# Rotary half of a two-branch attention kernel: score tiles 0 and 1, their exponentials and their normalising put in front of the query projection, its swaps and its sine product

## The chip, the cores and the metric

The kernel runs on one core of a Trainium2 chip. The metric is the device time of the whole program in microseconds, as the median of several executions; lower is better. One further execution is taken by the hardware profiler, and its trace gives the rows shown here. Engine names in it: PE is TensorE's matrix multiplication and PEld its weight load, DVE is VectorE, ACT is ScalarE, POOL is GpSimd, SP is SyncE, which issues DMAs.

## The reference, cut to what matters

```
xn  = layernorm(x)                                  # x: 2 x 512 x 256
out = x + attention(xn; 16 heads of 128, biases)    # the second half of the kernel
        + rotary_block(xn)
rotary_block(h):
    r = rmsnorm(h)
    q, k, v = r@wq (16 heads), r@wk (4), r@wv (4)
    q = q*cos + rotate_half(q)*sin ;  k likewise
    p = softmax(causal(q@k.T / sqrt(128)))          # per head and batch, 512 x 512
    y = h + (p@v)@wo
    return y + top-4-of-32 experts(rmsnorm(y)) + shared expert
```

All is float32. Large products are split into a high and a low float32r part and run as three matmul passes.

## The kernel before, in words

There are 64 units, one for each head and batch row of an attention: units 0 to 31 belong to the rotary attention (HALF = 32), 32 to 63 to the other one, which also carries the experts as guests. A program of steps n = -2 to 63 is written out by hand, and each engine has its own `step(n, it)` with its own list of operations; semaphores hold the engines together. In the rotary half (n up to 29) step n does the following for the next unit, n + 1, and the one after it.

TensorE: the query projection of unit n + 2 (`project(chs[0])`, six passes into a bank `j`, `zb` or `ob`), score tiles 0 and 1 of unit n + 1 (`scores`, L1071; tile 0 is a plain float32 product of 128 x 128 at L1084, tiles 1 to 3 are three passes each at L943, 256, 384 and 512 columns wide), where there is one a turn of the other branch's rows (`over_from`, kind XN), the last two transpositions of unit n's probabilities, score tiles 2 and 3, two halves of an output projection (`ob`; the first of them ahead of the transpositions if n % 4 is 0 or 1), the weighted values of unit n (`attend`), a key or value projection or a turn of values (`chs[1:2]`, in three steps of four), and the first eight transpositions of unit n + 1 (`turn_probs`, L1090). Those wait for all four normalised tiles of unit n + 1.

VectorE adds the mask to a score tile and takes its negated maximum (`mask_scores`, L1601, which also frees the score bank), inverts the sums (`invert`, L1607), takes the low halves of transposed probabilities (`probs_lo`, L1616), multiplies the projected query by the cosine (`chunk`, L1648), adds the sine part (`rope_sum`, L1694), and does the accumulations. ScalarE swaps the halves of the projected query (`chunk_a`, L1328 and L1329), takes the exponentials (`exp`, L1288), copies the high halves of transposed probabilities (`probs_hi`, L1303) and of the rotated query (`chunk_b`, L1418). POOL multiplies the swapped query by the sine (`q_sin`, L837), normalises the four tiles (`normalise`, L739), takes the low half of the rotated query (`q_lo`, L843) and splits weights (L723, L727). Score tile 0 of the unit after waits for that low half.

By n % 4: 0 projects a key at its end; 1 carries that key's swap and cosine product and projects a value; 2 adds the key's rotary sum and turns the value; 3 evicts it. VectorE's list has the cosine product of the query first if n % 4 is 0 or 2, and behind the inversion of tile 2 if it is 1 or 3. In every step the inversions of tiles 0 and 1 stand behind the mask of tile 2.

Of the kernel before, what the change touches and what calls it, by code (L numbers as in the profile page):

```python
# [5 lines left out]
def attention_pair_moe_kernel(  # L6
# [45 lines left out]
    HALF = NH * B  # L52
# [171 lines left out]
    with ctx:  # L224
# [403 lines left out]
        def _(pool):  # L628
# [103 lines left out]
            def normalise(n, it, tiles=range(TB)):  # L732
                if -1 <= n < UNITS - 1 and n not in ACT_NORMS:
                    u = n + 1
                    for i in tiles:

                        until_apart(pool, r_done, TB * u + i + 1, it, TB * GS)
                        piece = pr[:, u % 2, P_OFF[i]:P_OFF[i] + (i + 1) * P]
                        pool.tensor_scalar(piece, piece, rinv[:, u % 2, i:i + 1], 1.0,  # L739
                                           ALU.mult, ALU.mult).then_inc(p_norm, 1)  # L740
# [90 lines left out]
            def q_sin(n, it):  # L831

                for kind, v, *_ in chunks_of(n):
                    if kind == "Qrope":

                        until(pool, sw_done[kind], v + 1, it, ROT_W[kind])
                        pool.tensor_tensor(swapped[kind], swapped[kind], sinT, ALU.mult).then_inc(rp_sin[kind], 1)  # L837
# [8 lines left out]
            def step(n, it):  # L846

                first_jobs = [j for j in jobs_of(n) if j[0] == "KV" and j[1] > GA]
                landed = pairs_of(n - 1)
                landed = [r for r in landed if r >= SHARED]  # L850
                if landed:
                    scatter_y(landed[0], 0)
                for job in first_jobs:
                    weights(job, it)
                weigh_choice(n)
                if n >= 0:
                    q_sin(n, it)
                    if landed:
                        scatter_y(landed[0], 1)
                    normalise(n, it, range(2))  # L860
                    if landed:
                        scatter_y(landed[1], 0)
                    normalise(n, it, range(2, TB))
                    if landed:
                        scatter_y(landed[1], 1)
                    q_lo(n, it)
                if n in (HALF, HALF + 2):
                    second_power((n - HALF) // 2)
                if n in MERGED:
                    merge(MERGED[n])  # L870
                triangle(n)
                send_rows(n, 0)
                for job in jobs_of(n)[1 if n == -2 else len(first_jobs):]:
                    if n == -2 and job[0] == "Q3":
                        pool.wait_ge(rope_in, 16)
                        q_sin(n, it)
                        first_powers(1)
                        q_sin(n + 1, it)
                    weights(job, it)
                send_rows(n, 1)  # L880
                name_choice(n)
                sum_choice(n)
                if n == -1:
                    normalise(n, it, range(TB - 1))
                    normal_power()
                if n in (HALF - 2, HALF - 1):
                    pool.wait_ge(bc_in, 32)
                    pool.wait_ge(ln_step, LN["xn", NT - 1])
                    half, b = NT // 2, n - (HALF - 2)
                    tiles = accB[:, b * half:(b + 1) * half, :]  # L890
                    pool.tensor_tensor(tiles, tiles, bO_t[:, :].unsqueeze(1).to_broadcast([P, half, D]),
                                       ALU.add).then_inc(bias_added, 1)
# [19 lines left out]
        def _(pe):  # L912
# [158 lines left out]
            def scores(u, i, it):  # L1071

                until(pe, s_free, TB * u + i + 1, it, TB * GS)
                if i == 0:
                    if u < HALF:
                        until(pe, rp_lo["Qrope"], u + 1, it, ROT_W["Qrope"])
                        if u % 4 == 0:
                            until(pe, rp_lo["Krope"], u // 4 + 1, it, ROT_W["Krope"])
                    else:
                        kept(pe, ("K", u))  # L1080
                ks = u // 4 % 2 if u < HALF else u % 2
                width = (i + 1) * P
                if i == 0:
                    m = pe.matmul(bS[0][:, 0:P], q_first(u), k_first(ks), start=True, stop=True)  # L1084
                else:
                    m = mm3(bS[i % 2][:, 0:width], lambda p: qT[:, u % 2, p, (i - 1) * P:i * P],
                            lambda p: kT[:, ks, p, 0:width], True, True)
                m.then_inc(s_mm, 1)
# [67 lines left out]
            def step(n, it):  # L1156
                chs = chunks_of(n) if n < UNITS else []
                if n < 0:
                    for ch in chs:
                        project(ch, it)  # L1160
                    if n == -1:
                        pe.wait_ge(x_lo, KD)
                        for i in range(TB):
                            scores(0, i, it)
                        pe.wait_ge(cx_ev, 1)
                        project(("Qrope", 2), it)
                        turn_xr(1)
                        for c in range(2):
                            turn_probs(0, c, it)
                    return  # L1170
                nxt = n + 1 < UNITS
                rotary = n + 2 < HALF
                if rotary and n:
                    project(chs[0], it)
                if nxt:
                    scores(n + 1, 0, it)
                    scores(n + 1, 1, it)
                if rotary:
                    for ch in over_from(n):
                        project(ch, it)  # L1180
                if not rotary:
                    guests(n, 1)
                    for ch in over_from(n):
                        project(ch, it)
                    guests(n, 2)
                    if n == UNITS - 1:
                        last_unit()
                        return
                    out_project(n, 0, it)
                    out_project(n, 1, it)  # L1190
                    turn_probs(n, 2, it)
                    if nxt:
                        scores(n + 1, 2, it)
                    guests(n, 3)
                    if nxt:
                        scores(n + 1, 3, it)
                    guests(n, 4)
                    for ch in chs[:2]:
                        project(ch, it)
                    attend(n, it)  # L1200
                    if n == UNITS - 2:
                        out_project(n + 1, 0, it)
                        out_project(n + 1, 1, it)
                    guests(n, 5)
                    if nxt:
                        turn_probs(n + 1, 0, it)
                    guests(n, 6)
                    if nxt:
                        turn_probs(n + 1, 1, it)
                    return  # L1210
                o_first = n % 4 < 2
                if o_first and 2 <= n:
                    out_project(n, 0, it)
                turn_probs(n, 2, it)
                scores(n + 1, 2, it)
                scores(n + 1, 3, it)
                if not o_first and 2 <= n:
                    out_project(n, 0, it)
                if 2 <= n:
                    out_project(n, 1, it)  # L1220
                if n == 0:
                    pe.wait_ge(x_lo, B * KD)
                attend(n, it)
                for ch in chs[1:2]:
                    project(ch, it)
                turn_probs(n + 1, 0, it)
                turn_probs(n + 1, 1, it)
# [21 lines left out]
        def _(act):  # L1249
# [171 lines left out]
            def step(n, it):  # L1421
# [21 lines left out]
                rotary = n + 2 < HALF  # L1443
                if not rotary:
# [36 lines left out]
                        kept(act, ("O", FINAL[SQUARED[n][0]]))  # L1481
                        squares(SQUARED[n])
                    return
                chunk_a(chs[0], it)
                exp(n + 1, 0, it)
                exp(n + 1, 1, it)
                probs_hi(n, 2, it)
                for ch in over_from(n):
                    chunk_a(ch, it)
# [20 lines left out]
        def _(ve):  # L1510
# [211 lines left out]
            def step(n, it):  # L1722
# [81 lines left out]
                    return  # L1804
                k_product, k_last = behind(n, 1, "Krope"), behind(n, 2, "Krope")
                v_last = behind(n, 1, "Vx")
                if not k_product and not v_last:
                    chunk(chs[0], it)
                mask_scores(n + 1, 2, it)
                invert(n + 1, 0, it)  # L1810
                invert(n + 1, 1, it)
# [8 lines left out]
                    chunk(ch, it)  # L1820
                normal_row(n, 0)
                invert(n + 1, 2, it)
                if k_product or v_last:
                    chunk(chs[0], it)
                for ch in k_last:
                    rope_sum(ch, it)
                invert(n + 1, 3, it)
# [250 lines left out]
```

## Time and profile before

| what | value |
|---|---|
| three executions | 750.94, 752.22, 752.93 us; median 752.22 us |
| the profiled execution: span from first to last instruction | 749.6 us, 2.6 us below that median (its time outside the span is not recorded) |
| rotary steps n = 1 to 29 in it | 33.92 to 287.5 us |
| busy: PE, DVE, ACT, POOL | 731.4 (98%), 572.2 (76%), 514.3 (69%), 491.7 (66%) us |
| mean granted TensorE clock | 0.999 of full speed |

A row of the timeline has the start in us from the span's start, the length in us, engine, line, operation, what it writes and reads, the count of instructions merged into the row, and in brackets the idle time of the engine before it and what ended it. Matmuls are pipelined, and their ends are modelled, so a busy TensorE can hide short waits; the chain of waits and the starts of rows are safer.

### The profile page before, as it was taken

To read this page: it belongs to the slowest core of one execution; us is meant where nothing else is said; L and a number is where in the kernel's file an instruction comes from. 1 tells how busy PE (TensorE), PEld (TensorE's weight loads), DVE (VectorE), ACT (ScalarE), POOL (GpSimd) and SP (SyncE) were. 2 spreads that over 40 slices of the span, in tenths; PEclk is the share of its full clock that TensorE was granted. 3 is DMA by queue.
4 is the path that set the end of the run, shared out by engine and by line. 5 is a ranking of instruction groups with operands and counts; after the bars stand their busy time and mean duration, and the time that the engine had idled before them with its cause. 6 is when DMAs were issued, how large, how long until landed. Compare 5 with 4: busy or idle time off the path is not lost.

```text
span 749.6 us, 14683 instructions
## 1 busy us (share of the span) xinstructions
PE 731.4 (98%) x4700; PEld 657.1 (88%) x4700; DVE 572.2 (76%) x1732; ACT 514.3 (69%) x1274; POOL 491.7 (66%) x559
## 2 busy tenths in 40 slices
PE   7889999999999999999999998999999999999997
PEld 4779898888888888899888897999999998999996
DVE  6888979797978887776788675677767766777675
ACT  4777777787777876677547666666667666676762
POOL 5767777777767776436486755557565865766555
PEclk9999999999999999999999999999999999999999
DMA  6001000000111399100111534476877877567735
GB/s 200 17 7 36 15 22 15 21 17 21 42 31 29 113 310 270 35 15 16 43 29 51 150 124 126 101 171 158 212 182 170 197 180 165 143 150 168 152 36 168
DMA packets 102724, 76.99 MB, mean 103 GB/s; under 512 B 6950, under 2 KB 101498, under 8 KB 102650
## 3 DMA queue, kind: packets, MB, share of 16 engines
q1 hardware_dynamic: 91890, 63.41, 29.6%
q0 software_dynamic: 10608, 12.61, 10.5%
q8 instruction: 38, 0.62, 0.4%
q14 instruction: 36, 0.29, 0.1%
q10 hardware_dynamic: 152, 0.06, 0.1%
HBM read 51.36 MB, written 24.69 MB: 101 GB/s over the span
## 4 chain that ended last, share of the span: by engine, by line
PE 69%; DVE 10%; ACT 8%; POOL 5%; DMA 4%; issue 3%; ACTq 0%; DVEq 0%; POOLq 0%
PE j L943 20%; PE zb L943 10%; PE ob L943 10%; PE s L943 9%; PE t L1102 8%; POOL probs L739 4%; DMA moe_sum_dram<-late,slot_tokens 3%; DVE probs L1601 2%; PE j L1047 2%; ACT probs L1288 2%; DVE probsT L1616 2%; DVE rope_sum L1648 1%; PE s L1084 1%; PE zb L1047 1%; PE ob L1047 1%
## 5 line engine op out<-in xcount | busy, mean ns | idle before, releaser
L739 POOL TENSOR_SCALAR probs<-probs,inv_sum 128x256 f32<-128x256 f32 (+1 forms) x235 | 143.4, 625 | 136.2 <-DVE inv_sum L1607 130.5
L1288 ACT ACTIVATE probs<-probs,neg_max 128x128 f32<-128x128 f32 (+3 forms) x256 | 143.1, 559 | 99.7 <-DVE neg_max L1601 97.6
L943 PE MATMUL s<-k_heads,q_heads 128*128 128x256 f32 (+2 forms) x576 | 137.8, 360 | 1.2 <-DVE neg_max L1601 1.0
L1601 DVE CUSTOM_DVE_ANT_0 probs<-s,mask 128x128 f32<-128x128 f32 (+3 forms) x256 | 120.4, 484 | 15.9 <-PE s L943 10.1
L828 POOL DMA_INDIRECT moe_sum_dram<-late,slot_tokens x63 | 103.0, 1635 | 26.1 <-ACT late L1376 14.1
L1616 DVE TENSOR_TENSOR probsT<-t,probsT 128x384 fp32r<-128x384 f32 x191 | 100.6, 547 | 15.1 <-ACT probsT L1303 14.8
L1303 ACT ACTIVATE probsT<-t 128x384 fp32r<-128x384 f32 x191 | 90.1, 489 | 18.3 <-PE t L1102 18.0
L1102 PE MATMUL t<-ident,probs 128*128 128x128 f32 x638 | 94.4, 275 | 3.4 <-POOL probs L739 1.7
L943 PEld LDWEIGHTS s<-k_heads,q_heads 128*128 128x128 f32 x576 | 90.7, 189 | 6.0 <-DVE neg_max L1601 2.1
L1102 PEld LDWEIGHTS t<-ident,probs 128*128 128x128 f32 x638 | 72.9, 141 | 11.6 <-POOL probs L739 7.7
L943 PE MATMUL zb<-probsT,v_heads 128*128 128x512 f32 (+2 forms) x351 | 69.2, 341 | 1.4 <-DVE probsT L1616 0.6
L943 PEld LDWEIGHTS zb<-probsT,v_heads 128*128 128x128 f32 x351 | 59.8, 188 | 9.3 <-issue 1.6
L837 POOL TENSOR_TENSOR rope_swapped<-rope_swapped,rope 128x512 f32<-128x512 f32 x32 | 41.9, 1310 | 38.7 <-ACT rope_swapped L1329 38.7
L943 PE MATMUL ob<-w_o,zT 128*128 128x256 f32 x408 | 56.8, 283 | 0.0
L943 PEld LDWEIGHTS ob<-w_o,zT 128*128 128x128 f32 x408 | 54.0, 189 | 2.6
L1607 DVE RECIPROCAL inv_sum<-row_sum 128x1 f32<-128x1 f32 x256 | 35.9, 156 | 26.2 <-ACT probs L1288 26.2
L943 PE MATMUL j<-xrT,w_qk 128*128 128x512 f32 x192 | 52.4, 408 | 0.3 <-DVE rope_sum L1648 0.3
L1288 ACT ACTIVATION_READ_ACCUMULATOR probs<-probs,neg_max 128x1 f32 x256 | 47.9, 187 | 0.0
L943 PE MATMUL j<-xnT,w_qk 128*128 128x512 f32 x174 | 44.1, 395 | 0.0
L750 POOL DMA_INDIRECT x_slots_dram<-late,dest x32 | 31.3, 979 | 17.6 <-issue 8.1
L943 PEld LDWEIGHTS j<-xrT,w_qk 128*128 128x128 f32 x192 | 33.9, 189 | 6.5 <-DVE rope_sum L1648 0.7
L843 POOL TENSOR_TENSOR q_heads<-rope_sum,q_heads 128x384 fp32r<-128x384 f32 x30 | 37.0, 1232 | 3.4 <-PE j L943 1.2
(295 smaller groups left out, 1656.5 us busy)
## 6 DMA issues: line engine op xcount, KB each, us to landing
x_slots_dram<-mask SPq DMA_DIRECT2D x1, 8480.0 KB, 40.0
late<-x_slots_dram SPq DMA_DIRECT2D x32, 265.0 KB, 4.6
late<-in_L_ffn_weg_dram SPq DMA_DIRECT2D x63, 128.0 KB
late<-in_L_ffn_weu_dram SPq DMA_DIRECT2D x63, 128.0 KB
late<-in_L_ffn_wed_dram SPq DMA_DIRECT2D x63, 128.0 KB
moe_sum_dram<-mask SPq DMA_DIRECT2D x2, 1152.0 KB, 7.1
raw_qk<-in_L_ffn_wq_dram SPq DMA_DIRECT2D x16, 128.0 KB, 2.5
raw_o<-in_L_ffn_wo_dram SPq DMA_DIRECT2D x8, 256.0 KB, 2.7
```

The lines of the kernel that those rows point to most:

```text
L739: pool.tensor_scalar(piece, piece, rinv[:, u % 2, i:i + 1], 1.0, ALU.mult, ALU.mult).then_inc(p_norm, 1)
L750: pool.indirect_dma_start(out=x_slots[:, :], out_offset=bass.IndirectOffsetOnAxis(ap=idx[:, t, k:k + 1], axis=0), in_=x2r[:, t, :], in_off ...
L828: pool.indirect_dma_start(out=moe_sum[j][:, :], out_offset=bass.IndirectOffsetOnAxis(ap=ids[:, r % 4, j:j + 1], axis=0), in_=yb[:, r % 2, ...
L837: pool.tensor_tensor(swapped[kind], swapped[kind], sinT, ALU.mult).then_inc(rp_sin[kind], 1)
L843: pool.tensor_tensor(qT[:, v % 2, 1], rot_sum((kind, v))[:, P:S], qT[:, v % 2, 0].bitcast(f32), ALU.subtract).then_inc(rp_lo[kind], 1)
L943: m = pe.matmul(dst, lhs(a), rhs(b), start=first and i == 0, stop=last_ and i == 2, skip_group_check=skip)
L1102: m = pe.transpose(turn_bank(u, c)[:, (j - lo_) * P:(j - lo_ + 1) * P], pr[:, u % 2, P_OFF[qt] + kt * P:P_OFF[qt] + (kt + 1) * P], ident[: ...
L1288: act.activation(piece, piece, ACT.Exp, bias=nmax[:, u % 2, i:i + 1], scale=-1.0, accum_out=rsum[:, u % 2, i:i + 1]).then_inc(e_done, 1)
L1303: act.activation(pT[:, 0, (first - 1) * P:(b - 1) * P], turn_bank(u, c)[:, (first - a) * P:(b - a) * P], ACT.Copy).then_inc(pt_hi, 1)
L1601: ve.tensor_tensor_reduce(pr[:, u % 2, P_OFF[i]:P_OFF[i] + width], bS[i % 2][:, 0:width], mask_t[:, S - width:S], INV_SCALE, BIG, ALU.add, ...
L1607: ve.reciprocal(rinv[:, u % 2, i:i + 1], rsum[:, u % 2, i:i + 1]).then_inc(r_done, 1)
L1616: ve.tensor_tensor(pT[:, 1, cs], turn_bank(u, c)[:, (first - a) * P:(b - a) * P], pT[:, 0, cs].bitcast(f32), ALU.subtract).then_inc(pt_lo, 1)
```

## The change

Within the steps n = 1 to 29 TensorE computes score tiles 0 and 1 of unit n + 1 before it projects the query of unit n + 2. ScalarE takes the exponentials of these two tiles before it swaps the projected query; POOL normalises the two tiles before it multiplies by the sine. VectorE takes the cosine product always behind the inversion of tile 2, where it had it first if n % 4 was 0 or 2. Step 0 keeps its order on ScalarE and POOL.

```diff
 POOL step(n, it)
                 if n >= 0:
-                    q_sin(n, it)
+                    early = 0 < n < HALF - 2
+                    if not early:
+                        q_sin(n, it)
                     if landed:
                         scatter_y(landed[0], 1)
                     normalise(n, it, range(2))
+                    if early:
+                        q_sin(n, it)
                     if landed:
                         scatter_y(landed[1], 0)
                     normalise(n, it, range(2, TB))
 TensorE step(n, it)
-                if rotary and n:
-                    project(chs[0], it)
                 if nxt:
                     scores(n + 1, 0, it)
                     scores(n + 1, 1, it)
+                if rotary and n:
+                    project(chs[0], it)
 ScalarE step(n, it)
-                chunk_a(chs[0], it)
-                exp(n + 1, 0, it)
-                exp(n + 1, 1, it)
+                if n:
+                    exp(n + 1, 0, it)
+                    exp(n + 1, 1, it)
+                    chunk_a(chs[0], it)
+                else:
+                    chunk_a(chs[0], it)
+                    exp(n + 1, 0, it)
+                    exp(n + 1, 1, it)
                 probs_hi(n, 2, it)
 VectorE step(n, it)
-                if not k_product and not v_last:
-                    chunk(chs[0], it)
                 mask_scores(n + 1, 2, it)
                 invert(n + 1, 0, it)
                 invert(n + 1, 1, it)
...
                 invert(n + 1, 2, it)
-                if k_product or v_last:
-                    chunk(chs[0], it)
+                chunk(chs[0], it)
```

## Rows read from the trace of the kernel before

**Rows 1.** The page: shares by engine of the chain that ended last.
```profile
PE 69%; DVE 10%; ACT 8%; POOL 5%; DMA 4%; issue 3%; ACTq 0%; DVEq 0%; POOLq 0%
```
**Rows 2.** Busy time by stage: stretch, length, engines' busy us, granted clock, DMA.
```profile
24.00:28.00 4.00, 2.56 (x18) 2.02 (x18) 3.77 (x11) 3.44 (x8) 2.48 (x3) 1.00 0.00 0
```
**Rows 3.** Waits from 30 to 288: who waited for whom, total us, times, longest.
```profile
POOL rope_swapped L837 <- ACT rope_swapped L1329: 34.8, 28, 2.8
...
POOL probs L739 <- DVE inv_sum L1607: 20.7, 43, 2.1
...
PEld t L1102 <- POOL probs L739: 7.2, 14, 1.6
```
**Rows 4.** Chain of waits, 28 to 150: start, us, what.
```profile
106.53 1.41 PE j L943 x6
...
113.40 1.20 POOL probs L739
...
115.73 1.41 PE j L943 x6
...
122.99 1.09 PE t L1102 x8
124.08 1.41 PE j L943 x6
...
130.98 1.05 PE t L1102 x8
132.02 1.41 PE j L943 x6
...
140.10 0.87 PE t L1102 x8
140.98 1.41 PE j L943 x6
```
**Rows 5.** Timeline of step n = 11 on VectorE, ScalarE and POOL.
```profile
124.43 1.14 DVE L1616 TENSOR_TENSOR probsT<-t,probsT 128x384 fp32r<-128x384 f32 x2
...
125.74 0.29 DVE L1601 CUSTOM_DVE_ANT_0 probs<-s,mask 128x128 f32<-128x128 f32 x1 [0.17 <-PE s L1084]
...
126.74 0.40 ACT L1288 ACTIVATE probs<-probs,neg_max 128x128 f32<-128x128 f32 x1
126.80 1.30 POOL L837 TENSOR_TENSOR rope_swapped<-rope_swapped,rope 128x512 f32<-128x512 f32 x1 [2.21 <-ACT rope_swapped L1329]
126.93 0.56 DVE L1601 CUSTOM_DVE_ANT_0 probs<-s,mask 128x384 f32<-128x384 f32 x1 [0.39 <-PE s L943]
...
128.07 2.81 POOL L739 TENSOR_SCALAR probs<-probs,inv_sum 128x128 f32<-128x128 f32 x4
...
128.56 0.72 ACT L1288 ACTIVATE probs<-probs,neg_max 128x512 f32<-128x512 f32 x1
...
130.96 1.01 POOL L843 TENSOR_TENSOR q_heads<-rope_sum,q_heads 128x384 fp32r<-128x384 f32 x1
```
**Rows 6.** Timeline of step n = 12 from the mask of tile 2 on.
```profile
135.50 0.56 DVE L1601 CUSTOM_DVE_ANT_0 probs<-s,mask 128x384 f32<-128x384 f32 x1
...
136.24 0.83 POOL L739 TENSOR_SCALAR probs<-probs,inv_sum 128x128 f32<-128x128 f32 x2 [0.20 <-DVE inv_sum L1607]
...
137.16 0.72 ACT L1288 ACTIVATE probs<-probs,neg_max 128x512 f32<-128x512 f32 x1 [0.35 <-DVE neg_max L1601]
137.29 0.59 POOL L739 TENSOR_SCALAR probs<-probs,inv_sum 128x384 f32<-128x384 f32 x1 [0.22 <-DVE inv_sum L1607]
...
138.26 1.08 POOL L739 TENSOR_SCALAR probs<-probs,inv_sum 128x512 f32<-128x512 f32 x1 [0.38 <-DVE inv_sum L1607]
```
**Rows 7.** Timeline of step n = 10: a weight split, the query's and the key's low half.
```profile
116.08 0.61 POOL L723 TENSOR_SCALAR w_o<-raw_o 128x512 fp32r<-128x512 f32 x1
...
123.01 1.57 POOL L843 TENSOR_TENSOR q_heads<-rope_sum,q_heads 128x384 fp32r<-128x384 f32 x1
123.03 0.68 DVE L1680 TENSOR_TENSOR k_heads<-rope_sum,k_heads 128x512 fp32r<-128x512 f32 x1
```

## The prediction

> **What bounds the kernel now.** I read the page first: by the chain of work that ended last, TensorE carries 69% of the span [rows 1], so time is won or lost where TensorE waits or works longer. The chain of waits, cut at the query projections, then gives the steps of the rotary half. A projection starts each step n; I call that moment T. Steps come in four kinds, by n modulo 4, and repeat to 0.02 us from n = 8 on: n = 9 starts at 106.53, n = 10 at 115.73, n = 11 at 124.08, n = 12 at 132.02, n = 13 at 140.98 [rows 4]. Their lengths are 9.20, 8.35, 7.94 and 8.96 us. In n = 11 and n = 12 the chain runs along TensorE from end to end. In n = 9 and n = 10 it leaves TensorE and returns through POOL's normalising (113.40 in n = 9) into the transpositions of the next unit's probabilities (122.99 in n = 10). The view of waits over the rotary half says what all such stalls are worth: 7.2 us in 14 waits of TensorE's weight loads [rows 3]. That is all the change can win there. The same view shows POOL idle 34.8 us before the sine product and 20.7 us before normalising: it has room, but the order of its work decides when the last tile is ready.
>
> The timeline of n = 11 shows that order [rows 5]. VectorE finishes the former step's low halves at 125.57 (124.43 + 1.14) and masks score tile 0 at 125.74; ScalarE swaps from 125.5 to 126.74, then takes the exponentials; POOL multiplies by the sine at 126.80, exactly while it would otherwise wait, and normalises four tiles in one piece from 128.07 to 130.88; TensorE turns them at 130.98. So the sine product now fills a hole that POOL has anyway.
>
> **The change part by part.** No instruction is added, removed or made cheaper, and none is a DMA. Five queues are reordered in steps 1 to 29: TensorE (score tiles 0 and 1 ahead of the projection), ScalarE (exponentials 0 and 1 ahead of the swaps), VectorE (cosine product behind the third inversion in two more kinds of step), POOL (tiles 0 and 1 ahead of the sine product), and through TensorE the moment at which the query's low half is wanted. SP's queue is untouched.
>
> *TensorE's own order.* Scores 0 and 1 and the projection are the same work in another order, so score tile 2 still ends at the same distance from T. In n = 11 its mask starts at T+2.85 (126.93, having waited for TensorE), in n = 12 at T+3.48 (135.50) [rows 5, 6]. Cost nothing in itself.
>
> *POOL.* VectorE inverts the sum of tile 0 only after it has masked tile 2; that order is not changed. In n = 12 normalising starts 0.74 us after that mask (136.24 against 135.50) [rows 6]. So in n = 11 POOL can begin tile 0 at T+2.85+0.74 = T+3.59 and no sooner, however early the exponential was. Behind it stand now, in a row, tiles 0 and 1 (0.83), the sine product (1.30), tile 2 (0.59) and tile 3 (1.08) [rows 5, 6], with some 0.05 of gaps: T+7.44, and the transposition 0.05 later at T+7.49. It takes 1.09 after a wait [rows 4], so the step is 8.58 instead of 7.94: +0.64. In n = 12 the same row of work gives 3.48+0.74+0.83+1.30+0.05+0.59+1.08+0.05 = T+8.12 for a transposition that TensorE started at T+8.08 (140.10) and ran through in 0.87: 8.12+1.09 = 9.21 against 8.96, +0.25. The cover that the sine product had, POOL's wait for tile 0, is gone, and 1.30 us move onto the path; about half is got back because POOL no longer waits later.
>
> *How tile 3 is priced.* Tile 3 takes 1.08 us where a copy of the same shape and engine takes 0.61 [rows 6, 7], and a query low half 1.57 in n = 10 against 1.01 in n = 11 [rows 5, 7], the low half while VectorE subtracts two tiles of SBUF (the key's low half at 123.03). I keep 1.08, since the rotary sum on VectorE still follows the sine product and so still falls on tiles 2 and 3. The Trainium skill (SBUF — State Buffer, Who interferes with whom) says that VectorE and GpSimd take turns on a shared port pair, held for a whole instruction; these rows agree. Were there no such blocking, the low half would be 1.01 in n = 10 as well and the stall that I price below at 0.6 would go: about 15.6 us instead of the 19.8 of the sum.
>
> *ScalarE.* Score tile 0 may be ready early, but VectorE's low halves end at T+1.49 [rows 5], so the first mask gains only 0.17 us. The first exponential starts some 0.35 later, T+1.85 (estimate from mask and read-out), the second at T+2.33, and the swaps at T+2.83 instead of T+1.43. ScalarE used to start this stretch with the swaps at T+1.43; now it idles until T+1.85, and with a gap of 0.09 all behind is 0.4 to 0.5 later, the last exponentials and, in n = 9, the key's swaps. In n = 9 the chain runs over those to tile 3, so +0.5. In n = 11 exponential 3 starts 1.82 after exponential 0 now (128.56, 126.74) [rows 5]; with the swaps (1.21) and a gap of 0.1 between them it comes at about T+5.0 instead of T+4.48. Tile 3 is normalised 1.10 after its exponential starts (138.26 against 137.16) [rows 6] and takes 1.08: T+7.2, below POOL's T+7.44, so not paid twice.
>
> *VectorE in n = 10.* Here the cosine product used to come first, waiting for the swaps, and held back the mask of tile 2; that is cured. But it now stands between inversions 2 and 3, with the key's rotary sum: exponential 2 is 0.6 before exponential 3, at T+4.4; inversion 0.75 later; 0.16 for it and 0.65 each for cosine product and key sum (estimates: VectorE's tile operations take 0.68 [rows 7] and overlap a little); 0.25 for inversion 3 to reach POOL. Tile 3 starts at T+6.9 at best and ends at T+8.0. Transposition T+8.05, step 9.14 instead of 8.35: +0.8.
>
> *The query's low half.* Scores now come directly behind the transpositions, where 1.41 us of projection stood between. They wait for POOL's low half, which follows normalising. In the trace it ends at 124.58 for n = 10 (123.01 + 1.57), 0.50 after the T of n = 11; in n = 11 at 131.97, just before the T of n = 12 [rows 4, 5, 7]. The former slack of 0.9 turns into a stall of 0.5 to 0.6 at the start of n = 11, and it shifts that step's mask 2 and POOL's whole row: +0.6. At the start of n = 10 a stall of 0.4 (n = 9's low half is lengthened alike, by the key's sine product) is mostly absorbed, because VectorE, not TensorE, sets tile 3 there. Behind the waiting score matmul stands all of TensorE, the projection too.
>
> *Sum.* Per four steps 0.5 + 0.8 + (0.64 + 0.6) + 0.25 = 2.8; seven such rounds from n = 1 to 28 give 19.5, and n = 29, without a key to rotate, counts like n = 12: 19.8 us. On the span of 749.6 that is 769.4; the median of the three runs is 2.6 above the span, so 752.2 + 19.8 = 772.0. The stalls of n = 9 and n = 10 are inside these lengths already. Bounds: without the low-half stall, and with n = 10 set by POOL alone (8.58 against 8.35, +0.2), a round costs 1.6 and the sum is 11; with the blocking of the low half (0.56) falling on one more step of four and 0.5 absorbed nowhere, a round costs 3.9 and the sum is 27.
>
> **The rivals.**
>
> *ScalarE alone (chance 0.13).* If POOL overlaps better than I think, say because inversion 0 comes earlier, tile 3 is bounded by its exponential: n = 11 gets its transposition at T+7.25 and a length of 8.34 (+0.4), n = 9 +0.5, the others nothing. Seven rounds: +6.5, about 759. Against it: the inversion's place in VectorE's list.
>
> *Faster (0.08).* The stalls of 7.2 us go and nothing takes their place: 745 to 748. This holds if normalising of tiles 0 and 1 is over before the swaps are, so that the sine product starts when it does now. The point that decides is POOL's start on tile 0: T+3.59 by the rows; it would need to be T+1.9 or so, with the inversions in front of the mask of tile 2. For it speaks that n = 10 now has its chain through projection, swaps and cosine product, which the change does cut.
>
> *No change (0.05).* TensorE's 7.9 to 9.0 us per step cover every delay, 750 to 754. Against it: in n = 11 tile 3 is ready 0.1 us before TensorE wants it (130.88 against 130.98) [rows 4, 5], so there is no cover.
>
> *The clock (0.02).* More stalls could bring TensorE from 2.4 to 1.2 GHz; if one step in four ran so, seven steps of 8 us would double, about +56, 828. In the stretch from 24 to 28 us, where TensorE was busy 2.56 of 4.00 us, the granted clock stayed 1.00 [rows 2], and no step here would be emptier. The Trainium skill (TensorE: Matmul & The Clock Gate, HAM oscillation — how this bites in real kernels) describes loops whose waits let the clock fall again and again; nothing in this trace shows it.
>
> **How the numbers follow.** My forecast has the remaining 0.72. The time is 772. Its own range is 763 to 785; with the smaller loss of the first rival the range of 8 in 10 is 758 to 785, which leaves out the faster, the unchanged, the clock and some tails. A measurement can tell about 0.3% (2.3 us) from no change: faster 0.08, same 0.05, slower 0.87.
>
> **What would show it.** After the change, in n = 11: POOL starts tile 0 some 0.74 after mask 2, the sine product stands between tiles 1 and 2, and TensorE stalls half a microsecond before the transposition and again before score tile 0, the latter on POOL's low half, which is no releaser of TensorE now. Step lengths would be near 9.7, 9.1, 9.2 and 9.2 us for n = 9 to 12. Waits of TensorE for POOL's normalising grow instead of going. Wrong would be: tile 0 normalised before mask 2 has ended, or TensorE's weight loads waiting less than 7 us for POOL over the half. The second half from n = 30 on should keep its length.

## Result and the profile after

| kernel | median of executions | ratio to before, 95% interval |
|---|---|---|
| before | 752.04 us (six, 750.94 to 754.58) | |
| after | 779.26 us (six, 777.98 to 781.94) | 1.0365 [1.0344, 1.0385] |

The change makes the kernel 27.2 us slower. The profiled execution after took 778.66 us and has a span of 776.9 us, 27.3 more than before. The rotary steps n = 1 to 29 grow from 253.5 to 279.9 us (+26.4), the part behind them from 462.1 to 463.9 (+1.7); the part ahead of them is 0.8 shorter. The granted clock is 1.00 over the whole rotary half.

The page of after, shares of the chain that ended last by engine, answers to [rows 1]:

```profile
PE 69%; POOL 10%; DVE 9%; ACT 6%; issue 3%; DMA 2%; ACTq 0%; DVEq 0%; POOLq 0%
```

POOL's share has doubled. The view of waits over the rotary half of after (30 to 315 us; who waited for whom, us in total, times, longest) answers to [rows 3]:

```profile
POOL probs L739 <- DVE inv_sum L1616: 85.7, 36, 4.3
...
PEld t L1106 <- POOL probs L739: 20.3, 28, 1.6
...
PE t L1106 <- POOL probs L739: 11.3, 20, 1.2
...
PE s L1088 <- POOL q_heads L843: 4.3, 7, 1.3
```

POOL's wait for the swaps, 34.8 us before, is gone from the list, but its wait for VectorE's inversions is now 85.7 instead of 20.7: POOL waits longer, only at another place. TensorE's weight loads wait 20.3 us for normalising instead of 7.2, and its products have a releaser that they did not have, POOL's low half (L843). The 0.59 of "issue" at 133.07 in the next view is a wait for that low half too: it ends at 133.56, 0.11 before score tile 0 starts.

The chain of waits of after over n = 10 and n = 11 (start, us, what) answers to [rows 4]:

```profile
122.42 1.43 POOL q_heads L843
123.85 0.14 issue
123.99 0.46 PE s L1088 x2
...
126.99 0.56 DVE probs L1610
...
127.73 0.83 POOL probs L739 x2
128.56 1.26 POOL rope_swapped L837
129.83 2.11 POOL probs L739 x2
...
131.98 1.09 PE t L1106 x8
133.07 0.59 issue
133.67 0.46 PE s L1088 x2
...
136.67 0.56 DVE probs L1610
...
137.41 0.83 POOL probs L739 x2
138.24 1.26 POOL rope_swapped L837
139.50 1.68 POOL probs L739 x2
...
141.23 1.09 PE t L1106 x8
...
142.40 0.46 PE s L1088 x2
```

Before, the chain of n = 11 ran along TensorE from end to end. Now one loop of four engines sets each step: POOL's low half releases the scores, the third score tile is masked, the mask releases the inversions that stand behind it, and POOL's row of tiles 0 and 1, sine product, tiles 2 and 3 follows without a gap until TensorE may transpose.

The timeline of n = 11 of after (columns as in [rows 5], to which it answers):

```profile
134.49 0.27 DVE L1610 CUSTOM_DVE_ANT_0 probs<-s,mask 128x128 f32<-128x128 f32 x1
...
136.67 0.56 DVE L1610 CUSTOM_DVE_ANT_0 probs<-s,mask 128x384 f32<-128x384 f32 x1 [1.55 <-PE s L947]
...
137.41 0.83 POOL L739 TENSOR_SCALAR probs<-probs,inv_sum 128x128 f32<-128x128 f32 x2 [3.84 <-DVE inv_sum L1616]
...
139.53 1.07 DVE L1703 TENSOR_TENSOR rope_sum<-rope_sum,rope_swapped 128x512 f32<-128x512 f32 x1 [0.41 <-POOL rope_swapped L837]
```

Tile 0 is masked at 134.49 and its exponential is done at 135.30, yet POOL stands idle 3.84 us, until mask 2 and the inversions behind it: 137.41 is 0.74 after the start of mask 2. In this step the early exponential buys nothing.

### The profile page after: what moved, and what is told of

It is laid out like the page before. It is cut to its first block, busy times and chain, and to the rows that moved or that the text cites. A ratio compares the mean times of both kernels' runs of the same rounds, so it can differ in the third digit from the quotient of the medians.

```text
span 776.9 us, 14683 instructions
## 1 busy us (share of the span) xinstructions
PE 738.5 (95%) x4700; PEld 657.0 (85%) x4700; DVE 576.2 (74%) x1732; ACT 517.3 (67%) x1274; POOL 490.0 (63%) x559
## 3 DMA queue, kind: packets, MB, share of 16 engines
q0 software_dynamic: 10608, 12.61, 10.1%
## 4 chain that ended last, share of the span: by engine, by line
PE 69%; POOL 10%; DVE 9%; ACT 6%; issue 3%; DMA 2%; ACTq 0%; DVEq 0%; POOLq 0%
PE j L947 20%; PE ob L947 9%; PE zb L947 9%; PE s L947 9%; PE t L1106 7%; POOL probs L739 6%; PE j L1051 3%; DVE probsT L1625 2%; POOL rope_swapped L837 2%; PE s L1088 2%; DVE probs L1610 2%; PE ob L1051 2%; PE zb L1051 2%; ACT probs L1292 2%; DVE rope_sum L1657 1%
## 5 line engine op out<-in xcount | busy, mean ns | idle before, releaser
L1610 DVE CUSTOM_DVE_ANT_0 probs<-s,mask 128x128 f32<-128x128 f32 (+3 forms) x256 | 118.1, 483 | 47.4 <-PE s L947 47.3
L947 PE MATMUL j<-xrT,w_qk 128*128 128x512 f32 x192 | 50.1, 396 | 0.3 <-DVE rope_sum L1657 0.3
L750 POOL DMA_INDIRECT x_slots_dram<-late,dest x32 | 31.4, 981 | 17.5 <-issue 8.1
L1422 ACT ACTIVATE q_heads<-rope_sum 128x384 fp32r<-128x384 f32 x32 | 16.8, 524 | 35.5 <-DVE rope_sum L1703 35.4
```

What stands on the lines that cost most here:

```text
L750: pool.indirect_dma_start(out=x_slots[:, :], out_offset=bass.IndirectOffsetOnAxis(ap=idx[:, t, k:k + 1], axis=0), in_=x2r[:, t, :], in_off ...
L947: m = pe.matmul(dst, lhs(a), rhs(b), start=first and i == 0, stop=last_ and i == 2, skip_group_check=skip)
L1610: ve.tensor_tensor_reduce(pr[:, u % 2, P_OFF[i]:P_OFF[i] + width], bS[i % 2][:, 0:width], mask_t[:, S - width:S], INV_SCALE, BIG, ALU.add, ...
```

## The experiments

Times are medians; "before" ran beside each set on the same chip (752.16 for the four parts alone, 751.67 for TensorE's or ScalarE's part put back and for each of the two cuts, 752.23 for the other four). One table tells the steps of all of them: the distance between the starts of score tile 0, read from the timeline, for n = 9 to 12, their sum (a round), seven times what the round has more than before's, and the difference of the medians. Measured in this way the wait of score tile 0 at the start of a step is counted to the step ahead of it.

| kernel | n=9 | n=10 | n=11 | n=12 | round | 7 rounds | medians |
|---|---|---|---|---|---|---|---|
| before | 9.20 | 8.35 | 7.95 | 8.95 | 34.45 | | |
| after | 10.06 | 9.68 | 8.73 | 9.43 | 37.90 | +24.2 | +27.2 |
| TensorE's order alone | 10.46 | 9.76 | 8.85 | 9.45 | 38.52 | +28.5 | +30.7 |
| POOL's alone | 9.22 | 9.44 | 8.50 | 9.13 | 36.29 | +12.9 | +11.9 |
| ScalarE's alone | 10.01 | 10.03 | 9.28 | 10.48 | 39.80 | +37.5 | +40.5 |
| VectorE's alone | 9.22 | 8.64 | 7.94 | 8.91 | 34.71 | +1.8 | +1.1 |
| after, TensorE put back | 10.00 | 9.44 | 8.65 | 9.58 | 37.67 | +22.5 | +24.4 |
| after, POOL put back | 10.30 | 9.46 | 8.43 | 9.07 | 37.26 | +19.7 | +21.8 |
| after, ScalarE put back | 10.53 | 10.36 | 9.39 | 9.46 | 39.74 | +37.0 | +37.7 |
| after, tile 0 on the sum | 9.63 | 9.36 | 9.04 | 9.23 | 37.26 | +19.7 | +22.3 |
| after, inversions early | 10.29 | 9.19 | 8.00 | 9.07 | 36.55 | +14.7 | +17.5 |
| both of these | 9.63 | 9.08 | 8.31 | 9.34 | 36.36 | +13.4 | +16.0 |
| before, key's swaps first | 9.24 | 8.37 | 7.95 | 8.94 | 34.50 | +0.4 | +2.2 |
| before, both waits cured | 9.23 | 8.33 | 7.94 | 8.96 | 34.46 | +0.1 | +2.1 |

The seven rounds account for each kernel's difference to about 3 us; the rest lies in the first steps, in n = 29 and in the second half.

**Each engine's order alone.** First TensorE's:

```diff
+                if nxt:
+                    scores(n + 1, 0, it)
+                    scores(n + 1, 1, it)
                 if rotary and n:
                     project(chs[0], it)
-                if nxt:
-                    scores(n + 1, 0, it)
-                    scores(n + 1, 1, it)
```

> Only TensorE's list is changed: score tiles 0 and 1 in front of the projection; ScalarE, VectorE and POOL as before. If scores that stand right behind the transpositions wait for POOL's low half and TensorE then starts empty, each step pays up to 0.5 us of stall and some 0.24 us of loading, and the projection comes later by the two score tiles and the stall, so swaps and sine product too: 2.5 to 4 us per four steps, 770 to 780 us. If the whole cost lies in POOL's order (sine product behind tiles 0 and 1), TensorE's order alone costs nothing: 751 to 755 us.

Measured 782.87 us (778.44 to 785.03), ratio 1.0378 [1.0337, 1.0420]. The waits of this kernel over the rotary half:

```profile
POOL rope_swapped L837 <- ACT rope_swapped L1329: 64.2, 29, 3.7
ACT rope_swapped L1328 <- PE j L943: 47.0, 29, 2.1
...
PEld s L1084 <- issue: 12.8, 22, 0.8
...
PE zb L943 <- DVE probsT L1616: 8.2, 26, 1.1
```

That is above the range of 770 to 780. The wait for the low half is there: in the chain of this kernel TensorE waits 0.59 before tile 0 of n = 11 (133.49 to 134.08), and tile 0 then takes 0.46. But ScalarE's list still has the swaps first, so it waits 47.0 us for a projection that now comes later (16.6 before), and the exponentials of two finished score tiles stand behind them in its queue. The weighted values (`zb`) wait 8.2 us for transposed probabilities, where they waited 0.6.

POOL's order alone is the POOL part of the change's diff.

> Only POOL's list is changed: tiles 0 and 1 normalised in front of the sine product. If POOL can begin tile 0 only 0.74 us after mask 2 and the sine product is then on its path, the steps get 0.64 (n = 11), 0.25 (n = 12), 0.75 (n = 10) and 0.1 (n = 9) longer: 1.75 us per four, 764 us. If POOL has room for it, as its idle time would say, nothing: 752 us.

Measured 764.04 us (762.97 to 764.49), ratio 1.0150 [1.0127, 1.0173]. Its waits:

```profile
POOL probs L739 <- DVE inv_sum L1611: 77.6, 36, 4.2
...
PEld t L1106 <- POOL probs L739: 21.8, 29, 1.6
```

The median is the 764 expected, with its parts otherwise shared out (n = 10 has +1.09 and not 0.75, n = 9 +0.02 and not 0.1). This isolates the row on POOL. TensorE's order is that of before, no low half is wanted early, and n = 11 takes 8.50 and n = 12 takes 9.13, +0.55 and +0.18 against before. So merely putting the sine product behind tiles 0 and 1 costs 11.9 us.

ScalarE's order alone is the ScalarE part of the change's diff.

> Only ScalarE's list is changed: exponentials 0 and 1 in front of the swaps. Scores still come behind the projection, so exponential 0 starts at T+2.0 and the swaps at T+3.0 instead of T+1.43; the sine product, still first on POOL, moves with them and four tiles stand behind it: about 1.5 us in n = 11, 1.2 in n = 10, 0.5 in n = 12, 0.7 in n = 9, 3.9 per four steps, 779 us. If only tile 3's exponential counts: 0.4 and 0.5 in two of four steps, 759 us.

Measured 792.64 us (790.62 to 796.37), ratio 1.0529 [1.0484, 1.0573]: more than either number. Its waits:

```profile
POOL rope_swapped L837 <- ACT rope_swapped L1329: 80.7, 28, 4.5
...
PE zb L943 <- DVE probsT L1621: 20.3, 25, 1.4
```

The second of these was not foreseen. The copy of the high halves (`probs_hi(n, 2)`) stands in ScalarE's list behind exponentials and swaps, whichever goes first. When the exponentials wait for score tiles that TensorE computes behind the projection, the whole list slides, and the weighted values of the present unit wait 20.3 us for their transposed probabilities (0.6 before).

VectorE's order alone is the VectorE part of the change's diff.

> Only VectorE's list is changed: the cosine product always behind inversion 2. Mask 2 of n = 10 comes 0.5 us earlier, inversion 3 waits for cosine product and key sum instead: nothing within 0.2 us per four steps, 751 to 754 us. If the cosine product between inversions 2 and 3 is what made n = 10 long in the changed kernel: 0.5 to 0.8 us per four steps, 756 to 758 us.

Measured 753.26 us (ten executions), ratio 1.0017 [0.9999, 1.0035]: not to be told from no change, though n = 10 is 0.29 longer. The four parts alone cost 30.7 + 11.9 + 40.5 + 1.1 = 84.2 us, together 27.2. Losses of lists that belong together don't add.

**One part put back.** After, with TensorE's part undone:

```diff
-                if nxt:
-                    scores(n + 1, 0, it)
-                    scores(n + 1, 1, it)
                 if rotary and n:
                     project(chs[0], it)
+                if nxt:
+                    scores(n + 1, 0, it)
+                    scores(n + 1, 1, it)
```

> The changed kernel with TensorE's list put back: projection first; ScalarE, VectorE and POOL as changed. If the wait of score tile 0 for POOL's low half and the reload behind it are the larger part of the loss, they go and POOL's row remains: about 2.4 us per four steps, 769 us. If POOL's row is all of the loss, 779 us. But scores then follow the projection and exponentials 0 and 1 the scores, so the swaps begin at T+3.0; if the transposed probabilities' high half behind them holds up the weighted values, as in the run with ScalarE's order alone, it is 785 us or more.

Measured 776.08 us, ratio 1.0314 [1.0287, 1.0342], between the first two numbers and below the third. The low half is no longer wanted early, but the weighted values wait 10.4 us for transposed probabilities, as in ScalarE's part alone. One wait went, another came.

After, with ScalarE's part undone:

```diff
-                if n:
-                    exp(n + 1, 0, it)
-                    exp(n + 1, 1, it)
-                    chunk_a(chs[0], it)
-                else:
-                    chunk_a(chs[0], it)
-                    exp(n + 1, 0, it)
-                    exp(n + 1, 1, it)
+                chunk_a(chs[0], it)
+                exp(n + 1, 0, it)
+                exp(n + 1, 1, it)
```

> The changed kernel with ScalarE's list put back: swaps first; TensorE, VectorE and POOL as changed. If the swaps' lateness behind the exponentials is the cost, it gets 5 to 7 us faster: 773 us. If POOL's row, tied to mask 2 and tile 0, is the cost, exponential 0 is now behind projection and swaps, ends after mask 2, and POOL starts tile 0 later still by some 0.6 us a step: 785 to 795 us.

Measured 789.38 us, ratio 1.0506 [1.0482, 1.0531]: as the second case expected. Given TensorE's new order, ScalarE's is worth 10 us: it is the answer to TensorE's, and costs 40.5 us only where that is missing.

After, with POOL's part undone:

```diff
-                    early = 0 < n < HALF - 2
-                    if not early:
-                        q_sin(n, it)
+                    q_sin(n, it)
...
-                    if early:
-                        q_sin(n, it)
```

> The changed kernel with POOL's list put back: sine product first; TensorE, ScalarE, VectorE as changed. Swaps end at about T+4.1 or later, then the sine product and four tiles (2.8) follow without a hole: T+8.2 against T+7.4 without the low half's stall, 0.5 to 0.8 us a step, 785 to 795 us. If POOL's new order by itself is the loss (12 us alone), 767 us.

Measured 774.00 us (772.76 to 776.26), ratio 1.0279 [1.0238, 1.0319]: which neither number had foreseen. POOL in n = 11 of this kernel, whose score tile 0 starts at 131.79:

```profile
135.31 1.30 POOL L837 TENSOR_TENSOR rope_swapped<-rope_swapped,rope 128x512 f32<-128x512 f32 x1 [3.62 <-ACT rope_swapped L1329]
136.59 2.51 POOL L739 TENSOR_SCALAR probs<-probs,inv_sum 128x128 f32<-128x128 f32 x4
```

The same row of work, 3.8 us, starts 3.52 us after score tile 0, when the swaps are done; in after it starts 3.74 us behind (137.41 - 133.67), when the inversions are done. So the two orders of POOL differ by 0.2 to 0.3 in such a step and 5 us in all. In both the row starts late because what releases it is late: the inversions in one, and in the other the swaps, which stand behind the exponentials.

**The two suspected ties of after, cut.** The plain float32 product of score tile 0 reads only the rotary sum, not the low half. So tile 0 can wait for the sum, and tile 1 for the low half:

```diff
-                        until(pe, rp_lo["Qrope"], u + 1, it, ROT_W["Qrope"])
+                        until(pe, rp_sum["Qrope"], u + 1, it, ROT_W["Qrope"])
...
+                if i == 1 and u < HALF:
+                    until(pe, rp_lo["Qrope"], u + 1, it, ROT_W["Qrope"])
```

> The changed kernel, but score tile 0 waits for the rotary sum that it reads, and only tile 1 for POOL's low half. If TensorE's stall at the start of a step is the wait for the low half with a reload behind it, tile 0 with its load (0.2 to 0.45 us) moves into the stall in each of 29 steps, up to 0.3 us each as far as mask 2 sets POOL's start: 770 to 774 us. If the stall has another releaser, 779 us.

Measured 773.97 us (771.76 to 777.32), ratio 1.0281 [1.0259, 1.0303], 5.3 us below after, as expected. So the wait of tile 0 for the low half, with TensorE's new start behind it, costs about that. In this kernel score tile 0 starts 0.93 after each transposition starts (131.00, 131.93), where after had 1.69 in n = 11 (131.98, 133.67).

The other tie is VectorE's place for the inversions:

```diff
-                mask_scores(n + 1, 2, it)
                 invert(n + 1, 0, it)
                 invert(n + 1, 1, it)
+                mask_scores(n + 1, 2, it)
```

> The changed kernel with inversions 0 and 1 ahead of the mask of tile 2 on VectorE in the rotary steps. If POOL's start on tile 0 is held by the inversion behind mask 2, POOL begins about 1 us earlier, tiles 0 and 1 run before the swaps end, and the sine product starts with the swaps' end: POOL's row ends about 0.3 us earlier (then bound by swaps and exponential 3), some 1 us per four steps, 771 to 774 us. If POOL's place in the order does not matter, 779 us, or a little more for mask 2 coming later.

Measured 769.16 us (768.23 to 769.62), ratio 1.0223 [1.0205, 1.0241], 10.1 us below after and more than the 5 to 8 expected. The step n = 11 is back to 8.00 (by score tile 0; the 0.59 that TensorE waits at its start stands in n = 10 here). What is left shows in the chain of this kernel from the end of n = 9 on:

```profile
118.50 1.19 POOL probs L739
...
119.77 1.43 POOL q_heads L843
...
121.34 0.46 PE s L1088 x2
```

POOL's tile 3 and low half still release the scores of n = 10.

Both cuts together (the two diffs above):

> The changed kernel with both single edits: inversions 0 and 1 ahead of mask 2, and score tile 0 on the rotary sum. If POOL's start and TensorE's start are two separate losses, the gains of 10.1 and 5.3 us add up: 764 us. If both act on the same path (an earlier mask 2), less: 767 us.

Measured 768.27 us (767.87 to 769.02), ratio 1.0197 [1.0159, 1.0235]: 0.9 below the second cut alone, not 5, near the 767 of the second case. The chain of this kernel at the start of n = 11:

```profile
128.41 1.57 POOL q_heads L843
...
130.12 0.59 PE s L947 x3
130.71 1.39 PE j L947 x6
```

Now tile 1's product waits for the same low half, with the projection behind it. The two cuts lie on one path, and the low half ends it.

**Was there anything to win?** On the kernel before, the waits of weight loads for POOL (7.2 us) were cured at their sources, without the change. First ScalarE takes the key's swaps ahead of everything in n = 9 and its like:

```diff
+                for ch in behind(n, 1, "Krope"):
+                    chunk_a(ch, it)
                 chunk_a(chs[0], it)
                 exp(n + 1, 0, it)
                 exp(n + 1, 1, it)
...
-                for ch in behind(n, 1, "Krope"):
-                    chunk_a(ch, it)
```

> The kernel before with one edit: in steps with n % 4 = 1 ScalarE swaps the key, which TensorE projected a step earlier, ahead of the query's swaps, into the 0.8 us in which it waited for the query projection, and no longer between the exponentials. If ScalarE's list sets tile 3 in these steps, exponential 3 comes 0.65 us earlier and the stall of about 0.3 us before the transpositions goes in seven steps, more in n = 1 and n = 5: 2 to 4 us faster, 748 to 750 us. If the sine product, 0.4 us later now, sets it: no change, 752 us.

Measured 754.46 us (twelve executions), ratio 1.0020 [0.9999, 1.0042]: no gain. Then also VectorE's list in n = 10 and its like:

```diff
-                if not k_product and not v_last:
+                if not k_product and not v_last and not k_last:
                     chunk(chs[0], it)
...
-                if v_last:
+                if v_last or k_last:
                     mask_scores(n + 1, 3, it)
...
-                if not v_last:
+                if not v_last and not k_last:
                     mask_scores(n + 1, 3, it)
...
-                if k_product or v_last:
+                if k_product or v_last or k_last:
                     chunk(chs[0], it)
+                invert(n + 1, 3, it)
                 for ch in k_last:
                     rope_sum(ch, it)
-                invert(n + 1, 3, it)
```

> The former edit, and in steps with n % 4 = 2 VectorE masks tile 2 at once, then tile 3, and takes the cosine product behind inversion 2 and the key's sum behind inversion 3; TensorE, POOL and the rest of ScalarE as before. If the cosine product in front of mask 2 made the stall of 0.27 us in these steps, another 1.5 to 2 us go: 746 to 748 us; with both stalls gone no more than 7.2 us can be won (745). If POOL's row behind the sine product holds these steps, no more than the former edit.

Measured 754.28 us (twelve executions), ratio 1.0018 [0.9997, 1.0039]: no gain. Yet the waits did go. In this kernel the chain runs along TensorE through the whole round; around the transpositions of n = 9 and n = 10 it has:

```profile
113.58 1.41 PE j L943 x6
114.99 0.87 PE t L1102 x8
115.87 1.40 PE j L943 x6
...
122.78 0.44 PE j L989 x4
123.21 0.98 PE t L1102 x8
124.19 1.40 PE j L943 x6
```

POOL's normalising, which stood in front of both transpositions before [rows 4], has left the chain, and the weight loads wait 3.0 us for it instead of 7.2. But the steps have the lengths of before. The rows of n = 9 say why. Before, the weighted values, the value's projection and the weight loads of the transpositions:

```profile
111.20 1.75 PE L943 MATMUL zb<-probsT,v_heads 128*128 128x512 f32 x9
112.93 1.65 PE L943 MATMUL j<-xrT,w_kv 128*128 128x512 f32 x6
114.64 1.09 PE L1102 MATMUL t<-ident,probs 128*128 128x128 f32 x8
114.64 0.86 PEld L1102 LDWEIGHTS t<-ident,probs 128*128 128x128 f32 x8 [0.50 <-POOL probs L739]
```

With both waits cured:

```profile
111.52 1.84 PE L943 MATMUL zb<-probsT,v_heads 128*128 128x512 f32 x9
111.52 1.64 PEld L943 LDWEIGHTS zb<-probsT,v_heads 128*128 128x128 f32 x9 [0.23 <-DVE probsT L1616]
114.74 0.89 PEld L1102 LDWEIGHTS t<-ident,probs 128*128 128x128 f32 x8 [0.19 <-POOL probs L739]
```

The 0.50 before was time of the weight load. The products ran until 114.58, so they lost 0.06, and 0.22 more because eight transpositions behind a wait take 1.09 instead of 0.87. Against these 0.28 stand 0.21 of a new wait: the key's early swaps push a copy of transposed probabilities back on ScalarE (L1303 starts 4.00 us after the step's T, at 110.64, instead of 3.55, at 110.08), and the weighted values start 4.88 us after the step's T (106.64) instead of 4.67 (106.53). In n = 10 the transpositions got 0.11 shorter (0.98 instead of 1.09), and the step 0.02. Over the rotary half the products of before waited only 1.7 us for normalising. It was bound by TensorE's own work and had some 0.4 us a round to give (0.28 and 0.11), and the new wait took half of that back. The rest does not show in the steps: the round is 34.46 instead of 34.45.

## Why the prediction came out as it did

The direction, the main mechanism (POOL's row behind mask 2, and the low half) and the range held; the size was 7 us short (772.0 against 779.26), and three of its steps were wrong: the stall that n = 10 was said to absorb, TensorE's order at no cost, and the 7.2 us that were to be won. The loss of 27.2 lies at the upper end of the 11 to 27 that its bounds gave. From the end of one transposition to the next, the way in which the prediction counted, n = 9 to 12 of after take 9.64, 9.58, 9.25 and 9.43 us.

**POOL's row in n = 11: held.** Tile 0 starts 0.74 after mask 2, the sine product stands between tiles 1 and 2, the row is 3.77 long, and TensorE waits for its end. The prediction gave 8.58 for this alone; with POOL's order alone the step takes 8.50. Moving the inversions in front of mask 2 takes the term away (8.73 to 8.00 by score tile 0).

**The low half in n = 11: held.** Predicted +0.6 on top, a step of 9.18; measured 9.25. TensorE waits from 133.07 to 133.67 for a low half that ends at 133.56 (132.00 + 1.56), and letting tile 0 go without it wins 5.3 us. That the step came out so close has some luck in it: mask 2 starts 3.60 behind the transpositions (133.07 to 136.67) where 3.45 was predicted, and POOL's row is 0.08 shorter.

**n = 9: +0.44 against +0.5.** The size is right, and the chain of after takes the path that was named, over ScalarE's key swaps to tile 3:

```profile
118.22 0.60 ACT rope_swapped L1332
...
121.15 1.19 POOL probs L739
```

Counted from the end of the transpositions (113.85), the key's swaps start at 4.37 and tile 3 at 7.30; before, they started at 3.94 (110.47) and 6.87 (113.40) behind T. Both are 0.43 later, the 0.4 to 0.5 that the prediction gave for ScalarE's later start. No run moved this alone, so it rests on the chain. With the inversions early, the step is still 9.57 (transposition at 110.18, next one at 119.75), so it is not POOL's start on tile 0.

**n = 10: the step that failed most.** The prediction said that a stall of 0.4 at its start "is mostly absorbed, because VectorE, not TensorE, sets tile 3 there", and gave +0.8. Measured +1.23. The chain goes from the low half (123.85) to the scores, mask 2 and POOL's row to the end: mask 2, and with it the row, starts later by the whole stall, and the row itself takes 4.2 us (127.73 to 131.94) instead of 3.8, as tiles 2 and 3 take 2.11 beside two rotary sums of VectorE and 1.68 beside the one of n = 11. VectorE's path was priced rightly, and POOL's came out longer. With the inversions early, the path over VectorE does set tile 3, and the step takes 9.10 from transposition to transposition (119.75 to 128.85), close to the 9.14 that the prediction had. On that path the stall is indeed absorbed: with tile 0 on the sum as well the step is 9.08 (119.31 to 128.39).

**TensorE's new start: left out of the sum.** The prediction costed TensorE's order "nothing in itself" and the waits at their length. But the two products of score tile 0, which follow the projection in 0.22 before, take 0.46 in the chain of after, where they start behind a wait. That is 0.24 in n = 10 to 12; in n = 9 the chain goes past it, over ScalarE. So n = 12 has +0.47 where +0.25 was predicted. With tile 0 on the sum, tile 0 takes 0.22 again there (at 141.14), and the step is 9.25 (140.04 to 149.29), +0.29.

**The sum.** Predicted 2.8 a round, measured 3.45: 4.6 us over seven rounds. The first steps and n = 29 have 2.2 more where 0.25 was counted, the second half 1.7, the first part 0.8 less: 19.8 + 4.6 + 1.9 + 1.7 - 0.8 = 27.2.

**What there was to win: wrong, without harm to the number.** "7.2 us in 14 waits of TensorE's weight loads ... is all the change can win" took a wait of weight loads for lost time. Both kernels that cure these waits show no gain. The rival "Faster" with its 745 to 748 had no such time to give. The Trainium skill (TensorE: Matmul & The Clock Gate, Architectural detail: the array is 16× 32×32, not 1× 128×128) says that TensorE's queue can pull weight loads ahead of products still running; the rows of n = 9 agree, a load idle for 0.50 us where products waited 0.06.

**The rivals.** "ScalarE alone" rested on an inversion that comes earlier; with inversions that do come earlier the time is 769.16 and not 759, and in its chain the low half still sets the start of n = 10. "No change" is out. The clock stayed at 1.00 in the rotary half.

**Tile 3 and the rotary sum.** VectorE's rotary sum of n = 11 takes 1.07 us beside POOL's normalising; over the half its median rose from 0.69 to 0.93, while the cosine product, of the same shape, kept 0.67. The Trainium skill (SBUF — State Buffer, Who interferes with whom) says that a VectorE instruction with two SBUF inputs contends with a GpSimd instruction that reads SBUF; the sum has two such inputs and the cosine product one, so these rows agree. Which of the two pays differs: here it is VectorE's sum, in the prediction's row of n = 10 it was POOL's low half (1.57 instead of 1.01), while VectorE's subtraction beside it kept 0.68.

## What to carry to other kernels

Before an operation is moved to fill a wait, follow what its consumer waits for in its own engine's list: here the early exponentials met an inversion that stands behind a later mask, and the idle 20.7 us of POOL became 85.7. A wait in the row of weight loads is worth only what the products beside it lose; a stretch whose chain runs along the fullest engine has little more to give to a new order (here some 0.4 us of a round of 34.45). Orders written by hand for several engines belong together: three of the four parts, each alone, cost 11.9 to 40.5 us, and together 27.2.

## What the runs showed of the hardware

In the profiled execution of after TensorE's granted clock fell below full speed in a stretch of the second half; in that of before it did not. In both TensorE waits about 3 us for the same transfer (2.94 and 3.05) and is equally busy around it. Stretch, length, busy time of PE, PEld, DVE, ACT and POOL with instructions, granted clock, DMA share, GB/s; first before, then after, then TensorE's order alone, in a stretch of no such wait:

```profile
455.00:475.00 20.00, 16.95 (x113) 15.36 (x112) 12.14 (x37) 12.05 (x29) 7.93 (x11) 1.00 0.40 123
```

```profile
480.00:500.00 20.00, 17.06 (x106) 15.49 (x105) 10.84 (x35) 11.43 (x27) 6.59 (x8) 0.91 0.42 128
```

```profile
380.00:390.00 10.00, 10.00 (x62) 9.20 (x61) 5.12 (x16) 4.46 (x12) 8.18 (x12) 0.79 0.21 62
```

A clock of 0.79 or 0.91 means that part of the stretch ran at 1.2 instead of 2.4 GHz, at 0.79 with TensorE busy throughout by the records. It happens without the change too: of the executions of before, those with a mean clock of 1.000 take 750.4 to 751.2 us, and one with 0.992 takes 756.3. Two executions of after with a mean clock of 0.993 have spans of 780.1 us, one with 0.999 has 776.2. So 4 to 6 us between executions of one kernel go with the clock, and part of what the seven rounds don't account for can be this: with the key's swaps first, six of twelve executions had 0.993, of before beside it five of 23 had 0.993 or less. In the profiled execution of after, 0.91 over 20 us makes up to 1.8 us (an estimate: 0.09 of 20 us), about the 1.7 by which its second half is longer. What sets it off these runs don't show.
